# Graph layer with edge loop: a second transposition of half a tile ahead of a folded tile's weight product

### What does this kernel compute?

```python
h = max(layernorm(x), 0)
m = clifford_linear(h[src] * rel[edge_type], msg_w, msg_b)      # one linear map, 256 x 256
m = m * sigmoid(rel[edge_type] @ gate_w.T + gate_b)
m = m * max(deg_src[src] * deg_dst[dst], 1) ** -0.5
h_agg = segment_sum(m, dst)
out = x + clifford_linear(h + h_agg, upd_w, upd_b)
```

### Which lines change?

`multiply_tile` gets one more transposition of the first half of `a_tile` into the first half of `ps_tile`, behind its wait. The product's first matmul overwrites that half.

```diff
                 def multiply_tile(c):
                     pe.wait_ge(tile_copied, c + 1)
+                    nc.tensor.transpose(ps_tile[:, 0, :], a_tile[:, 0, :], t["ident"][:, :])
                     for f in range(2):
                         for a in range(2):
                             mm = nc.tensor.matmul(ps_tile[:, f, :], a_tile[:, a, :], t["w_agg"][:, a, f * P:f * P + P], start=(a == 0), stop=(a == 1))
```

### What did one profiled run look like?

The page is one execution under the profiler, slowest core; times in us unless marked ns, Lnnn a source line. Parts: engine busy times, 40 slices in busy tenths (PEclk is TensorE's granted clock), DMA queues, the critical chain, the costliest instruction groups (busy, mean ns, idle before and its releaser), DMA issues. The chain is left out here.

```text
span 2346.7 us, 55502 instructions
## 1 busy us (share of the span) xinstructions
PE 2241.1 (96%) x18731; PEld 2190.0 (93%) x18731; DVE 2023.2 (86%) x2734; ACT 1880.0 (80%) x2577; POOL 1646.6 (70%) x1711
## 2 busy tenths in 40 slices
PE   5899389999999999999999999999999999999999
PEld 4789289999999999999999999999999999999987
DVE  8898678888888888888888888888888888888877
ACT  6875478888888888888888888888888888888875
POOL 7733577777777777777777777777777777777731
PEclk9899689999999999999999999999999999999999
DMA  9244944554555555555555555555555555555536
GB/s 311 90 148 146 288 129 132 132 132 132 132 130 138 141 137 139 141 141 138 141 140 138 140 141 140 139 141 137 139 140 137 137 140 137 136 139 139 135 84 208
DMA packets 262813, 340.68 MB, mean 145 GB/s; under 512 B 35381, under 2 KB 210835, under 8 KB 262767
## 3 DMA queue, kind: packets, MB, share of 16 engines
q0 software_dynamic: 76768, 212.01, 34.3%
q1 hardware_dynamic: 180415, 122.83, 17.9%
q10 hardware_dynamic: 5584, 5.24, 0.8%
HBM read 299.66 MB, written 40.29 MB: 145 GB/s over the span
## 5 line engine op out<-in xcount | busy, mean ns | idle before, releaser
L956 POOL DMA_INDIRECT hrow<-h_tab,idx x1563 | 1478.5, 946 | 491.5 <-issue 463.0
L1105 PE MATMUL ps_rel<-table,one 128*128 128x258 f32 x12504 | 1610.2, 285 | 27.5 <-ACT one L1023 23.2
L1105 PEld LDWEIGHTS ps_rel<-table,one 128*128 128x128 f32 x12504 | 1544.8, 190 | 33.1 <-issue 30.7
L1015 ACT ACTIVATE one<-typ_b,rel_id 128x768 fp32r<-128x768 f16 x783 | 675.6, 929 | 2.9 <-DMA typ_b<-typ_row 2.9
L1219 DVE TENSOR_TENSOR ps_rel<-ps_rel,hrow 128x771 f32<-128x771 f32 x521 | 503.6, 967 | 191.4 <-PE ps_rel L1105 168.7
L1008 ACT CAST high<-ps_rel 128x771 fp32r<-128x771 f32 x521 | 419.5, 805 | 307.1 <-DVE ps_rel L1219 306.9
L1023 ACT ACTIVATE one<-one 128x2304 fp32r<-128x2304 f32 x261 | 557.3, 2135 | 0.0
L1225 DVE TENSOR_TENSOR low<-ps_rel,high 128x771 fp32r<-128x771 f32 x521 | 500.1, 960 | 40.5 <-ACT high L1008 23.6
L1124 PE MATMUL ps_sum<-high,member 128*128 128x258 f32 x1563 | 396.7, 282 | 2.4 <-DVE acc L1239 2.4
L1124 PE MATMUL ps_sum<-low,member 128*128 128x258 f32 x1563 | 395.9, 282 | 0.0
L1124 PEld LDWEIGHTS ps_sum<-high,member 128*128 128x128 f32 x1563 | 296.4, 190 | 2.6 <-issue 2.6
(11 more groups left out here) (140 smaller groups left out, 987.9 us busy)
## 6 DMA issues: line engine op xcount, KB each, us to landing
typ_b<-typ_row SPq DMA_DIRECT2D x261, 192.0 KB
hrow<-h_tab,idx POOLq DMA_INDIRECT x1563
base_out<-work SPq DMA_DIRECT2D x49, 256.0 KB, 2.1
work<-in_x SPq DMA_DIRECT2D x48, 256.0 KB, 2.9
acc<-in_x SPq DMA_DIRECT2D x6, 1792.0 KB, 15.3
h_tab<-acc SPq DMA_DIRECT2D x10, 899.5 KB, 10.5
acc<-base_out SPq DMA_DIRECT2D x50, 128.0 KB
out<-acc SPq DMA_DIRECT2D x50, 128.0 KB
```

Source lines behind the costliest of these rows:

```text
L956: nc.gpsimd.indirect_dma_start(rows, None, dram[table], bass.IndirectOffsetOnAxis(ap=index, axis=0)).then_inc(landed, 16)
L1015: last = nc.scalar.activation(one[:, g, k, :].rearrange("p (r n) -> p r n", r=TRI), typ_b[:, g, :, 0:2 * P], ACT.Abs, bias=t["rel_id"][:, ...
L1105: mm = nc.tensor.matmul(ps_rel[q % 2][:, m, 0:z.DM], one[:, g, k, col:col + P], t["table"][:, k, a, :], start=(k == 0 and a == 0), stop=(k ...
```

### How fast was the old version?

| | before |
|---|---|
| median of the timed runs | 2347.69 us |
| profiled execution, its own time | 2348.42 us |
| its span in the profile | 2346.7 us |
| TensorE matmuls, busy | 2241.1 us (96%), 18731 |
| VectorE, busy | 2023.2 us (86%) |
| ScalarE, busy | 1880.0 us (80%) |
| GpSimd, busy | 1646.6 us (70%) |
| mean granted TensorE clock | 0.981 |

### What was expected?

TensorE was taken to bound the edge loop with folded tiles (busy 398.55 of 400.00 us). Nothing removed, 50 x 0.083 = 4.1 us added: 2347.7 + 4.1 = 2351.8 us (+0.18%), range 2350.2 to 2354.0 us.

### Did it help?

Run time stayed within half a per cent, up by 0.16%.

| | before | after |
|---|---|---|
| median of the timed runs | 2348.56 us (22 runs, 2347.68 to 2352.70) | 2352.14 us (22 runs, 2349.50 to 2356.41) |
| ratio | | 1.0016, 95% interval 1.0010 to 1.0022 |
| span of the profiled execution | 2346.7 us | 2350.8 us |
| TensorE matmuls, busy | 2241.1 us, 18731 | 2243.5 us, 18781 |
| mean granted TensorE clock | 0.981 | 0.982 |

The kernel is slower by 0.16%: 0.0016 x 2348.56 = 3.8 us (2.3 to 5.2 us); the two medians differ by 3.6 us. With 22 runs in place of three, the median of the kernel before moved from 2347.69 to 2348.56 us.

A forecast was written before the change was run, and what follows sets the result against it.

The forecast's parts named there:

- the line of 0.2%: Whole kernel: limit at 2352.4 us between within 0.2% (chance 0.58) and slower by over 0.2% (chance 0.39).
- TensorE is the pacemaker: Edge loop with folded tiles: TensorE busy 398.55 of 400.00 us; VectorE and ScalarE cannot give back an added issue interval.
- the sum: Over the 50 folded tiles: 50 x 0.083 = 4.1 us added, bounds 3.5 and 5.5 us.
- The hole ahead of the product: TensorE's short gap before the weight product, 1436.73 to 1436.84 us; claimed not to hide the added transposition.
- the reason given for it: Ahead of the weight product: the transposition stands behind the same wait as the product, so the gap should not hide it.
- The price of 0.083 us: Each folded tile on TensorE: mean cost of one added transposition, from 0.07 to 0.095 us each in two turns.
- its upper bound: Per folded tile: 0.11 us, one float32 product pass, in case the first starts late; 5.5 us in all.
- The strongest way to the other side: Folded tiles: transposition costs a full float32 pass or more, 5.5 us, 2353.2 us; slower by over 0.2% had chance 0.39.
- The mechanism given there: TensorE at the weight product: changing between a transposition and an ordinary matmul empties the array, costing 0.11 us or more.

### Why the prediction came out as it did

**The outcome and its cause.** The kernel became slower by 0.16% (interval 0.10 to 0.22%), some 3.8 us. The main cause is 50 extra turns of TensorE, which sets the pace of the loop, at a net price of 65 ns each: 50 x 0.065 = 3.25 us at the place of the edit. The transposition takes 137 ns there, and the product behind it got 72 ns shorter (813 instead of 885 ns). The forecast was 2351.8 us, +4.1 us and within 0.2%. The median is 2352.14 us, 3.6 us above that of the kernel before. The size is close by luck: two errors in the price nearly cancelled, and the interval reaches just over the line of 0.2%.

**TensorE is the pacemaker, and what is added to it is not given back.** This held. (The folded tiles begin earlier than the prediction has it: the first weight product stands at 735 us and not after 790. Their number, 50, is what the sum used.) Of the 65 ns at the spot, 62 are in the period of the loop (one tile, two steps). With eight transpositions in place of one, 901 ns of transpositions and a product 73 ns shorter give 828 ns at the spot, and the period grew by 818. The small hole at the start of the even steps, which is also ended by ScalarE's one-hots, shrank by 37 ns (716 instead of 753 ns from the first summing matmul to `relate`), and other spots together grew by some 27 ns.

**The hole ahead of the product does not hide the transposition.** This held, and so did the reason given for it. The first instruction behind the hole, product or transposition, starts 97 to 101 ns behind the end of ScalarE's one-hot activation in each of the 50 tiles. With the transposition moved ahead of the waits for the one-hots, into the hole, the product started no later than without it (986 against 985 ns from the first summing matmul), and the kernel's ratio to the one before was 1.0010, with an interval that begins at 1.0000; in the trace, what time was left (34 ns a tile) stood at another spot, the start of the even step, where the same edit had changed the order of three waits.

**The price of 0.083 us is the step that failed, by two errors that went against each other.** It was read from the two transpositions of a turn, as the distance from the first of them to the next `relate` matmul, 0.14 to 0.19 us, divided by two. First, that distance ends too early: the first 258-column matmul behind a 128-column one is recorded only about 30 ns behind it, and the one after that 202 ns later instead of 121. Behind one turn of the kernel before, the first `relate` matmul alone, the first two, and two in the stream:

```profile
1459.80 0.37 PE L1105 MATMUL ps_rel<-table,one 128*128 128x258 f32 x1
1459.80 0.48 PE L1105 MATMUL ps_rel<-table,one 128*128 128x258 f32 x2
1460.12 0.40 PE L1105 MATMUL ps_rel<-table,one 128*128 128x258 f32 x2
```

The missing time is in the second distance. On average over the turns, two transpositions and one `relate` matmul took 160 + 202 = 362 ns, so the two took 241, or 0.12 us each. The direct measures are 109 ns (seven of eight in a row) and 103 ns (a third one in the turn, where 50 of them made the loop 4.9 us longer). Second, the sum took the product as unchanged, and its upper bound even allowed for a late first pass. That pass had taken 185 ns to the next start because it was the first instruction behind the wait: with the transposition moved into the hole it took 184 ns again, and with a transposition between hole and product it fell to 112. So the transposition takes 137 ns behind the wait, the product gives back 72, and the net is 65, a fifth below the 83 that had been forecast.

**The strongest way to the other side** was that the transposition costs a full float32 pass, 0.11 us, and so 5.5 us. For its own turn that is true, 109 ns against 112. In the turn, where it had no start-up to take over, one more transposition cost 98 ns a tile and a ratio of 1.0022. What kept the changed kernel under 0.2% was not a cheap transposition but the start-up of 73 ns that the product no longer paid; the transposition had 28 ns over its usual 109 there, which one in a turn can also have without a hole (132 ns on average, 108 to 162). The mechanism given there, that the change from transposition to ordinary matmul empties the array, did not show: behind a transposition the product's passes were 112 ns apart from the first on.

The Trainium skill, page "TensorE: Matmul & The Clock Gate", section "LDWEIGHTS (loading the stationary operand)", puts a weight load at its columns divided by 1.2, in ns; for 128 columns that is an estimate of 107 ns. The distances between starts agree in size: with weights loaded for every instruction, transpositions stood 109 ns apart, float32 passes 112, and matmuls with twice the moving columns only 121. The rows of the loads themselves are longer and overlap, a median of 138 ns for the added transposition and 192 ns for the product (changed kernel):

```profile
L1083 PEld LDWEIGHTS ps_rel<-ident,a_tile_in_loop x50: 138/138/142, 736.0 to 2235.0; 128*128 128x128 f32 x50
L1086 PEld LDWEIGHTS ps_rel<-w_agg,a_tile_in_loop x400: 192/192/221, 736.0 to 2235.8; 128*128 128x128 f32 x134
```

No run here changed the weight load alone, so that it is what limits them is not shown.

### What carries over to other kernels?

Price an added instruction by the distance of starts over a run of equal ones, or up to the second instruction behind it; a boundary between shapes can put 80 ns on the wrong side. Ask which instruction is first behind a wait that holds the engine up: here it paid a start-up, so an addition that took its place cost less than the same addition in the middle of a stream (65 against about 100 ns), and in the hole ahead of the wait it cost nothing. Where medians differ by less than a quarter per cent, the period of the loop in the trace, averaged over its tiles, can tell what the timed runs cannot, though one trace is one execution.

### What did the runs show of the hardware?

- A float32 transposition of 128x128 took as long on TensorE as one pass of a float32 matmul of that size: 109 against 112 ns between starts, at a granted clock of 1.00. Each float32 matmul of the product showed as two such passes, four calls as eight.
- The first matmul behind a wait that held TensorE up had 185 ns to the next start instead of 112 when it was a product pass, and 193 to 196 instead of 121 when it was a `relate` matmul of 258 columns: 73 ns in both cases. When it was a transposition it had 137 instead of 109, but the first transposition of a turn, with no hole ahead of it, had 132 on average, so those 28 ns may have another cause.
- From the end of ScalarE's activation to the start of the product that waited for it took 98 to 101 ns in each of 50 tiles. At the first `relate` of an even step it was 98 to 123 ns, and 143 to 145 ns once another wait had been moved ahead of the one for ScalarE.
- At a change from 128 to 258 moving columns, the next start is recorded some 30 ns behind the last and the one after it 202 ns later, where 112 and 121 would be the usual distances: the sum is nearly the same, its split is not.
